# Two embedding fields of the last tile fetched row by row on SyncE instead of by GpSimd gathers

**Profile.** One profiled execution on the slowest core, in us unless ns is written; L12 is line 12 of the kernel. 1 busy time (PEld: TensorE's weight loads), 2 busy tenths in 40 slices (PEclk: granted clock), 3 DMA queues, 4 the chain that ended last, 5 costly groups with the idle time before them and its releaser, 6 DMA issues.

```text
span 289.3 us, 3386 instructions
## 1 busy us (share of the span) xinstructions
PE 244.4 (84%) x1168; PEld 194.1 (67%) x1168; DVE 119.5 (41%) x242; ACT 72.4 (25%) x125; POOL 203.8 (70%) x215
## 2 busy tenths in 40 slices
PE   0069778989699979989799979989799979979796
PEld 0047546868588858858588858868588858858585
DVE  2737645437431524226231525226231525127443
ACT  3436444413030402113030402113030412013041
POOL 4877777777777777777777777777777777777200
PEclk9997799999799999999799999999799999999999
DMA  6878888363233432333234332433333332333100
GB/s 212 265 206 219 240 240 231 21 108 28 25 35 26 30 26 34 27 27 27 26 34 27 26 27 32 28 26 27 26 27 27 26 27 28 28 28 27 17 2 1
DMA packets 11881, 18.38 MB, mean 64 GB/s; under 512 B 4096, under 2 KB 5504, under 8 KB 11872
## 3 DMA queue, kind: packets, MB, share of 16 engines
q0 software_dynamic: 6656, 6.94, 28.7%
q1 hardware_dynamic: 5216, 11.33, 12.0%
HBM read 18.25 MB, written 0.00 MB: 63 GB/s over the span
## 4 chain that ended last, share of the span: by engine, by line
POOL 47%; PE 21%; issue 16%; DMA 9%; DVE 4%; ACT 1%; POOLq 1%; ACTq 0%
POOL emb L254 47%; DMA emb<-in_table,rows 8%; PE acc L294 8%; PE acc L302 4%; DVE pair_sum L608 3%; PE xT L276 2%; PE Z L355 1%; PE Z L356 1%; PE Z L363 1%; PE acc L355 1%; DMA cat<-in_x_cat 1%; PE acc L356 1%; DVE x_lo L589 1%; ACT x_hi L468 1%; PE xT L342 1%
## 5 line engine op out<-in xcount | busy, mean ns | idle before, releaser
L254 POOL DMA_INDIRECT emb<-in_table,rows x208 | 202.8, 975 | 65.7 <-issue 61.9
L294 PE MATMUL acc<-w_hi,x_hi 128*128 128x512 f32 x208 | 90.4, 435 | 0.0
L294 PE MATMUL acc<-w_lo,x_hi 128*128 128x512 f32 x208 | 85.4, 410 | 0.0
L302 PE MATMUL acc<-w_hi,x_lo 128*128 128x512 f32 x208 | 67.2, 405 | 0.0
L589 DVE TENSOR_TENSOR x_lo<-xT,x_hi 128x256 fp32r<-128x256 f32 (+1 forms) x56 | 22.6, 404 | 103.1 <-ACT x_hi L468 102.9
L468 ACT ACTIVATE x_hi<-xT 128x256 fp32r<-128x256 f32 (+1 forms) x56 | 20.7, 369 | 166.2 <-PE xT L276 166.2
L276 PE MATMUL xT<-ident,emb 128*128 128x128 f32 x104 | 22.6, 293 | 41.6 <-DMA emb<-in_table,rows 40.9
L276 PEld LDWEIGHTS xT<-ident,emb 128*128 128x128 f32 x104 | 12.1, 142 | 55.5 <-DMA emb<-in_table,rows 39.3
L294 PEld LDWEIGHTS acc<-w_hi,x_hi 128*128 128x128 f32 x208 | 41.6, 200 | 8.6 <-ACT x_hi L468 1.2
L302 PEld LDWEIGHTS acc<-w_hi,x_lo 128*128 128x128 f32 x208 | 40.9, 197 | 9.4
L294 PEld LDWEIGHTS acc<-w_lo,x_hi 128*128 128x128 f32 x208 | 41.7, 200 | 6.8
(11 more groups left out here) (79 smaller groups left out, 178.5 us busy)
## 6 DMA issues: line engine op xcount, KB each, us to landing
raw<-in_W SPq DMA_DIRECT2D x18, 512.0 KB, 5.0
emb<-in_table,rows POOLq DMA_INDIRECT x208, 3.3
emb<-in_w_num SPq DMA_DIRECT2D x1, 504.8 KB, 4.1
raw<-in_v_num SPq DMA_DIRECT2D x1, 416.0 KB, 3.5
xnum<-in_x_num SPq DMA_DIRECT2D x8, 48.0 KB, 2.8
vectors_all<-in_vectors SPq DMA_DIRECT2D x1, 384.0 KB, 4.9
cat<-in_x_cat SPq DMA_DIRECT2D x1, 104.0 KB, 2.1
raw<-in_x_num_rows SPq DMA_DIRECT2D x1, 52.0 KB, 3.9
```

The costliest lines, as they stand in the source:

```text
L254: pool.indirect_dma_start(emb[p][:, f * ROW:(f + 1) * ROW], None, table, bass.IndirectOffsetOnAxis(ap=rows[p][:, f:f + 1], axis=0),).then_ ...
L294: pe.matmul(acc[p][h][:, :], x_hi[slot(p, g)][:, n * P:(n + 1) * P], w[:, k, h * BANK:(h + 1) * BANK], start=False, stop=False)
L302: mm = pe.matmul(acc[p][h][:, :], x_lo[slot(p, g)][:, n * P:(n + 1) * P], w1_hi[:, k, h * BANK:(h + 1) * BANK], start=False, stop=last and ...
```

**Old kernel.**

| | before |
|---|---|
| median time, 3 runs | 294.15 us (293.25 to 294.76) |
| profiled execution's span | 289.3 us |
| TensorE matmul busy | 244.4 us (84%) |
| GpSimd busy | 203.8 us (70%), 208 gathers of 975 ns |
| VectorE / ScalarE busy | 119.5 us (41%) / 72.4 us (25%) |
| DMA queues, share of 16 engines | software 28.7%, hardware 12.0% |

**Reference program.**

```python
lin = bias + x_num @ w_num + lin_cat[fid, x_cat].sum(axis=1)
vn = x_num[:, :, None] * v_num[None, :, :]
vc = v_cat[fid, x_cat]                       # 26 rows of 64 per sample
v = jnp.concatenate([vn, vc], axis=1)
sum_v = v.sum(axis=1)
interactions = 0.5 * (sum_v * sum_v - (v * v).sum(axis=1)).sum(axis=1, keepdims=True)
deep_in = jnp.concatenate([x_num, vc.reshape(vc.shape[0], -1)], axis=1)
h = relu(deep_in @ W1 + b1)                  # 1024
h = relu(h @ W2 + b2)                        # 512
h = relu(h @ W3 + b3)                        # 256
return lin + interactions + h @ Wo + bo
```

**Change tried.** Fields 24 and 25 of tile 7 leave the gathers. SyncE reads their 256 row numbers from SBUF into registers, two at a time, and starts one DMA per row (260 bytes) into a buffer of its own, `emb_alone`: 8 samples before the numeric loads, then 32, 32, 32 and 24 samples behind the loads for tiles 3 to 6. ScalarE copies the buffer into tile 7's embedding buffer ahead of its part for group 3 of that tile. TensorE's turn of group 6 of that tile waits for this copy. The GpSimd and ScalarE loops run two rounds instead of three, and tiles 6 and 7 are written out.

```diff
+ALONE = 2
+ALONE_FROM = FIELDS - ALONE
+ALONE_STEPS = [8, 40, 72, 104, 128, 128]
...
+            def load_alone(b0, b1):
+
+                c = (TILES - 1) * FIELDS + ALONE_FROM
+                for b in range(b0, b1):
+                    found = nc.values_load_multi_w_load_instructions(
+                        cat[b:b + 1, c:c + ALONE], engines=[mybir.EngineType.SP], min_val=0,
+                        max_val=FIELDS * VOCAB - 1, skip_runtime_bounds_check_because="VectorE clamps the row numbers")[1]
+                    for j, row in enumerate(found):
+                        sp.dma_start(emb_alone[b:b + 1, j * ROW:(j + 1) * ROW],
+                                     table[bass.ds(row, 1), :]).then_inc(alone_loaded, 16)
...
+            sp.wait_ge(rows_step, 5)
+            load_alone(0, ALONE_STEPS[0])
             sp.wait_ge(w_lo_ready, CHUNKS)
...
-            with sp.Fori(0, (TILES - 2) // 2) as i:
-                for p in range(2):
-                    sp.wait_ge(xnum_ready, 2 * i + p + 1)
-                    load_xnum(2 * i + p + 2, p)
+            for t in range(2, TILES):
+                sp.wait_ge(xnum_ready, t - 1)
+                load_xnum(t, t % 2)
+                if t >= 3:
+                    load_alone(ALONE_STEPS[t - 3], ALONE_STEPS[t - 2])
...
-            with pool.Fori(0, (TILES - 2) // 2) as i:
+            def gather_over(t, p, fields=FIELDS):
+                pool.wait_ge(x_turned, group_no(t - 1, 0))
+                pool.wait_ge(sum_done, t - 1)
+                pool.wait_ge(sq_done, t - 1)
+                gather(t, p, fields)
+
+            with pool.Fori(0, (TILES - 4) // 2) as i:
                 for p in range(2):
...
+                    gather_over(2 * i + p + 2, p)
+            gather_over(TILES - 2, 0)
+            gather_over(TILES - 1, 1, ALONE_FROM)
...
-                pe.wait_ge(gathered[p][g], 2 * len(BLOCKS[g]) * GATHERED * use)
+                if last and g == GROUPS - 1:
+                    pe.wait_ge(alone_home, 1)
+                else:
+                    pe.wait_ge(gathered[p][g], 2 * len(BLOCKS[g]) * GATHERED * use)
...
+            def bring_home(p):
+
+                act.wait_ge(alone_loaded, P * ALONE * 16)
+                act.wait_ge(x_turned, group_no(TILES - 2, 0))
+                act.wait_ge(sum_done, TILES - 2)
+                act.wait_ge(sq_done, TILES - 2)
+                act.activation(emb[p][:, ALONE_FROM * ROW:], emb_alone[:, :], ACT.Copy).then_inc(alone_home, 1)
...
+                if last:
+                    bring_home(p)
                 x_part(t, p, 3)
```

More of the change, by code:

```diff
@@ L87, in deepfm @@
         rows = [sb(f"rows{p}", [P, FIELDS], I32) for p in range(2)]
+        emb_alone = sb("emb_alone", [P, ALONE * ROW])
         emb = [sb(f"emb{p}", [P, FIELDS * ROW]) for p in range(2)]
@@ L127, in deepfm @@
         gather_open = sem("gather_open")
+        alone_loaded = sem("alone_loaded")
+        alone_home = sem("alone_home")
         stored = sem("stored")
@@ L248, in _, with gather @@
                                pattern=[[-1, P]], channel_multiplier=1).then_inc(ident_ready, 1)
-            def gather(t, p):
+            def gather(t, p, fields=FIELDS):
                 pool.wait_ge(rows_ready, t + 1)
                 pool.sem_inc(gather_open, 1)
-                for f in range(FIELDS):
+                for f in range(fields):
                     pool.indirect_dma_start(
@@ L261, in _, with turn_x @@
             gather(1, 1)
-            with pool.Fori(0, (TILES - 2) // 2) as i:
+            def gather_over(t, p, fields=FIELDS):
[4 more added lines that the diff above has]
+            with pool.Fori(0, (TILES - 4) // 2) as i:
                 for p in range(2):
[L265 to L268, removed]
+                    gather_over(2 * i + p + 2, p)
+            gather_over(TILES - 2, 0)
+            gather_over(TILES - 1, 1, ALONE_FROM)
         @block.tensor
         def _(pe):
-            def turn_x(t, p, g, use):
-                pe.wait_ge(gathered[p][g], 2 * len(BLOCKS[g]) * GATHERED * use)
+            def turn_x(t, p, g, use, last=False):
+                if last and g == GROUPS - 1:
+                    pe.wait_ge(alone_home, 1)
+                else:
+                    pe.wait_ge(gathered[p][g], 2 * len(BLOCKS[g]) * GATHERED * use)
                 for n, k in enumerate(BLOCKS[g]):
@@ L321, in layer1, with layer1_end @@
                 lo_products(t, p, g, 1)
-            def layer1_end(t, p, use, first, between=None):
+            def layer1_end(t, p, use, first, last=False, between=None):
                 g = GROUPS - 1
@@ L328, in layer1_end @@
                 lo_products(t, p, g - 1, 0)
-                turn_x(t, p, g, use)
+                turn_x(t, p, g, use, last)
                 hi_products(t, p, g - 1, 1, first)
@@ L425, in tile @@
                     layer1(t, p, g, use, first)
-                layer1_end(t, p, use, first, between=(lambda: turn_h1(t, 0, hT)) if last else None)
+                layer1_end(t, p, use, first, last, between=(lambda: turn_h1(t, 0, hT)) if last else None)
             pe.wait_ge(ident_ready, 1)
@@ L485, in squares, with tile @@
                                ACT.Square, accum_out=emb_sq[:, :]).then_inc(sq_done, 1)
-            def tile(t, p, first=False):
+            def bring_home(p):
[4 more added lines that the diff above has]
+                act.activation(emb[p][:, ALONE_FROM * ROW:], emb_alone[:, :], ACT.Copy).then_inc(alone_home, 1)
+            def tile(t, p, first=False, last=False):
                 def split_chunks(n):
@@ L520, in _ @@
             tile(1, 1, first=True)
-            with act.Fori(0, (TILES - 2) // 2) as i:
+            with act.Fori(0, (TILES - 4) // 2) as i:
                 for p in range(2):
                     tile(2 * i + 2 + p, p)
+            tile(TILES - 2, 0)
             t, p = TILES - 1, (TILES - 1) % 2
+            tile(t, p, last=True)
             take_h1(t, p)
```

**Predicted.** GpSimd's gather stream was taken to bound the kernel, but the dropped gathers to lie beside the path to the end, with copy and SyncE work adding nothing: 294.15 - 0 = 294.2 us, range 292.6 to 305 us.

**Effect.** The edit cost 6.2% of the run time.

The changed kernel took 311.0 us (median of 4 runs, 310.68 to 312.48) against 293.7 us (median of 4) before it in the same session: a ratio of 1.0618, 95% interval 1.0571 to 1.0666. It is slower by 6%, or 17.3 us. Ratios leave out executions over 1.5% above the fastest of their kernel, so they can differ a little from the quotient of the medians. The profiled execution's span is 308.5 us, 19.2 us more than the 289.3 us of before.

The account below looks back on a forecast made before the run.

Parts of the forecast that it names:

- The step that dropping the gathers of fields 24 and 25 gives nothing: End of GpSimd's stream in tile 7: the path leaves at field 23, so dropping two later gathers saves 0 us.
- The step that ScalarE's copy of the two fields adds nothing: ScalarE before group 3 of tile 7: it mostly waits for TensorE there, so the copy adds 0 us.
- The step that a sample costs SyncE at least 0.92 us: SyncE's row fetches: two DMA issues 0.46 us apart make at least 0.92 us per sample, plus an unpriced register load.
- the 1.48 us that are allowed: SyncE from about 60.6 us: 177 us for 120 samples before tile 7's numeric load, 1.48 us per sample.
- the forecast of no change: Whole kernel: 294.2 us, with 55% for a time within 0.5% of before.
- 38% of the chances: Whole kernel: the chance given to a time slower by over 0.5%.
- a term with no row at all: SyncE's register load of two row numbers: no profile row prices it; 0.56 us allowed for load and address work.
- The slower case: SyncE: at 1.6 us per sample tile 7's numeric load goes out at 252.6 us, some 15 us late; end near 305 us.
- the idle time of TensorE that the forecast let absorb: TensorE, if tile 7's numeric load is late: its few us of idle time absorb part of some 15 us.

**Why the prediction was wrong.**

The main cause of the 17.3 us is the order of SyncE's queue, not the DMAs as such. Fetching two rows for one sample holds SyncE for 1.63 us, so 32 samples take 52.3 us where a tile of the kernel takes 32.3 us, and the loads of the numeric inputs stand between such blocks. Those of tiles 6 and 7 were issued at 219.5 and 259.0 us, VectorE stood still for 12.25 and 10.06 us for them, and TensorE behind it. With the numeric loads moved to ScalarE's queue and all 256 row fetches kept, the kernel took 293.8 us, ratio 0.9954 (0.9908 to 0.9999) to the kernel before, instead of 311.0 us. With only the row fetches added to the kernel before, it took 309.3 us, ratio 1.0533 (1.0474 to 1.0591).

**The step that dropping the gathers of fields 24 and 25 gives nothing: right.** The path to the end leaves the stream of gathers at field 23, and group 6 (fields 24 and 25) is turned behind 3 us of TensorE's products. With the two gathers dropped and nothing in their place the time was 293.95 us, ratio 1.0025 (0.9985 to 1.0065). With fields 22 and 23 dropped instead it was 292.4 us, ratio 0.9975 (0.9945 to 1.0006): not clear of the kernel before, but 1.5 us below the kernel without fields 24 and 25 in the means of ten (95% interval about 0.5 to 2.5 us), where 1.6 us were expected. TensorE's wait before group 5 (fields 20 to 23) was gone from the trace.

**The step that ScalarE's copy of the two fields adds nothing: right as far as shown.** It took 0.31 us with no wait of its own, even in the kernel whose numeric loads were on time.

**The step that a sample costs SyncE at least 0.92 us, and most likely no more than the 1.48 us that are allowed: this step failed, and with it the forecast of no change.** The limit of 1.48 us was nearly sound (1.46 us with the start and the loads that the next paragraph works out); a sample then cost 1.63 us. The two issues together took only 0.49 us, less than the 0.92 us put down for them, but the register load of two row numbers took 0.75 us and the address work with its gaps 0.39 us. The floor of 0.92 us was borrowed from loads over 96 partitions, not from DMAs of one row, and 38% of the chances was too little for a term with no row at all, within a margin of 0.56 us. The two errors nearly cancelled, so the limit was missed by 0.15 us only. That is little per sample, yet it comes 120 times.

**The slower case, that at 1.6 us per sample the load of tile 7's numeric inputs goes out at 252.6 us, 15 us late, and the kernel ends near 305 us: the right mechanism, sized too small.** The load went out at 259.0 us. From the first register load near 62.05 us, 120 samples of 1.63 us and three numeric loads of 0.33 us give 62.05 + 196 + 1 = 259 us; the forecast had started at 60.6 us and left out the loads between the blocks. Of the 6.4 us between 252.6 and 259.0 us the samples make 4, the start 1.4 and the loads 1. In the kernel before, VectorE began the split of these inputs at 240.38 us, and the load took 2.7 us to land, so it had to go out at 237.7 us: it was 21.3 us late. (From 62.05 us and with 1 us for the loads, (237.7 - 62.05 - 1) / 120 = 1.46 us were allowed per sample.) The second half of the split came 261.98 - 240.63 = 21.35 us later than before, and the end 19.2 us later. The way between in TensorE's timeline, the kernel before first and the changed kernel behind it (the first products of tile 7's group 0, then the turns of groups 3 and 5 before, and of group 5 after):

```profile
249.44 0.39 PE L294 MATMUL acc<-w_hi,x_hi 128*128 128x512 f32 x1
...
260.49 0.44 PE L276 MATMUL xT<-ident,emb 128*128 128x128 f32 x2 [1.45 <-DMA emb<-in_table,rows]
...
270.27 0.44 PE L276 MATMUL xT<-ident,emb 128*128 128x128 f32 x2 [1.62 <-DMA emb<-in_table,rows]
```

```profile
272.57 0.40 PE L313 MATMUL acc<-w_hi,x_hi 128*128 128x512 f32 x1
...
289.50 0.38 PE L295 MATMUL xT<-ident,emb 128*128 128x128 f32 x2
```

At group 0's products the distance has grown to 272.57 - 249.44 = 23.1 us, as TensorE restarts at half its clock. At group 5's turn it is 289.50 - 270.27 = 19.2 us, as at the end: 3.9 us were regained, 3.1 us of them the two waits for gathers, which are gone. So the idle time of TensorE that the forecast let absorb 294.15 + 15 - 305 = 4 us was sized rightly; the restart, 23.1 - 21.35 = 1.8 us, was not in it. That case also left out that the load of tile 6 would be late, but the end was set by that of tile 7, which SyncE's own work held up to 259.0 us. The windows of the changed kernel show the clock (columns: stretch, length, busy us and instructions of TensorE, its weight loads, VectorE, ScalarE, GpSimd, then granted clock, DMA share, GB/s):

```profile
252.00:262.00 10.00, 1.73 (x8) 1.05 (x6) 0.24 (x2) 0.28 (x1) 7.56 (x9) 0.80 0.36 31
262.00:266.00 4.00, 3.31 (x8) 2.54 (x9) 0.95 (x3) 0.60 (x1) 3.09 (x4) 0.50 0.31 26
266.00:270.00 4.00, 4.00 (x19) 3.51 (x18) 2.06 (x4) 1.47 (x3) 3.09 (x4) 0.71 0.43 29
270.00:275.00 5.00, 5.00 (x24) 4.05 (x23) 0.19 (x1) 0.39 (x1) 3.78 (x5) 1.00 0.33 26
```

After the stall of 8.96 us TensorE comes back at a granted clock of 0.50, which is 1.2 GHz, and is at full clock from 270 us on; the kernel before has 1.00 from 241 us to its end. The TensorE page of the Trainium skill (TensorE: Matmul & The Clock Gate, What's actually happening) says that the clock drops to this level when the engine has been idle, and the trace agrees. The range ended at 305 us, the time of the slower case itself: for a term with no row, that left no room above it.

**What to carry to other kernels.**

Before an idle queue is given work, compare the length of each block with the time until the next thing that stands behind it in the queue. A small load that is always on time stops an engine, and through it all others, once it waits behind 32 samples at 1.63 us each; with the small loads on another queue the same row fetches cost nothing (293.8 us). Before gathers are dropped, look for the one at which the chain leaves the stream: here the last two lay behind it and were worth nothing.

**What the runs showed of the hardware.**

- A register load of two row numbers from SBUF on SyncE took 0.74 us in the median (0.63 to 0.91 us, 128 of them), three times one issue of a row DMA (0.26 us in the median, 0.22 to 0.32 us). The numeric loads, over 96 partitions, took 0.33 to 0.43 us to issue on the same queue.
- 256 DMAs of 260 bytes, spread over the run, left GpSimd's step of 1.25 us as it was: with the numeric loads on ScalarE's queue the last 16 steps took 270.08 - 250.07 = 20.0 us, before 266.90 - 246.91 = 20.0 us.
- A step of the gather stream does not repeat its latency exactly: most land 3.3 us after their start, while in the run without fields 22 and 23 the one before group 3's turn took 4.72 us, from 260.27 to 265.00 us, which is the wait of 1.19 us seen there.
